# Own tokens before the weights, roots by power on GpSimd, and combine reductions by quarters

**Trace summary.** The page is one execution under the profiler, slowest core; times in us unless marked ns, Lnnn a source line. Parts: engine busy times, 40 slices in busy tenths (PEclk is TensorE's granted clock), DMA queues, the critical chain, the costliest instruction groups (busy, mean ns, idle before and its releaser), DMA issues.

```text
span 429.9 us, 6571 instructions; the slowest of 8 cores (424.6 to 429.9 us)
## 1 busy us (share of the span) xinstructions
PE 380.4 (88%) x1848; PEld 236.1 (55%) x1848; DVE 332.8 (77%) x913; ACT 297.5 (69%) x764; POOL 274.8 (64%) x260
## 2 busy tenths in 40 slices
PE   0486598999997998799999979999999998999996
PEld 0344355556664654466556647665556655666543
DVE  1269956977888799957999797986968898858951
ACT  1486869798984867459676957589659879644650
POOL 2337564658667959878599948898596927234420
PEclk9999979999998999889999998999999999999999
DMA  7950610000100010000100010000100000220000
GB/s 192 307 114 2 195 45 1 2 2 0 45 0 2 1 44 1 2 0 1 43 2 1 2 43 2 0 2 2 42 2 0 2 1 2 98 100 2 0 0 26
DMA packets 5774, 14.20 MB, mean 33 GB/s; under 512 B 478, under 2 KB 2654, under 8 KB 5100
## 3 DMA queue, kind: packets, MB, share of 16 engines
q1 hardware_dynamic: 5164, 12.74, 10.0%
q10 hardware_dynamic: 576, 1.05, 0.9%
HBM read 13.50 MB, written 0.26 MB: 32 GB/s over the span
## 4 chain that ended last, share of the span: by engine, by line
PE 32%; DVE 18%; ACT 18%; POOL 17%; issue 11%; DMA 3%; DVEq 0%; SPq 0%; ACTq 0%; POOLq 0%
PE ps_x L434 10%; POOL disp L331 8%; PE ps_a L450 4%; POOL comb L343 4%; DVE csum L980 3%; DVE gmax L896 3%; POOL disp L318 3%; PE ps_out L563 3%; DMA w_raw<-w 3%; ACT disp L681 3%; ACT e L715 2%; PE ps_l L138 2%; PE ps_l L137 2%; PE ps_l L139 2%; DVE disp L903 2%
## 5 line engine op out<-in xcount | busy, mean ns | idle before, releaser
L331 POOL TENSOR_TENSOR disp<-disp,dinv 128x512 f32<-128x512 f32 x128 | 136.1, 1063 | 116.2 <-DVE dinv L918 114.9
L434 PE MATMUL ps_x<-disp,xn 128*128 128x512 f32 x256 | 138.3, 624 | 10.6 <-POOL disp L331 5.9
L681 ACT ACTIVATE disp<-disp 128x512 f32<-128x512 f32 x128 | 80.5, 629 | 36.6 <-POOL disp L318 34.0
L910 DVE TENSOR_REDUCE dsum<-disp 128x16 f32<-128x512 f32 x128 | 86.5, 676 | 23.3 <-ACT disp L681 23.1
L137 PE MATMUL ps_l<-phiT,xT 128*128 128x512 f32 x128 | 99.5, 777 | 1.5 <-DVE disp L903 1.4
L715 ACT ACTIVATE e<-e,neg_max 128x256 f32<-128x256 f32 (+1 forms) x128 | 56.7, 446 | 20.3 <-DVE neg_max L954 20.1
L896 DVE TENSOR_REDUCE gmax<-ps_l 128x16 f32<-128x512 f32 x72 | 47.8, 664 | 17.7 <-PE ps_l L139 17.3
L434 PEld LDWEIGHTS ps_x<-disp,xn 128*128 128x128 f32 x256 | 41.6, 193 | 28.8 <-issue 14.3
L138 PE MATMUL ps_l<-phiT,xT 128*128 128x512 f32 x128 | 51.4, 401 | 0.0
L139 PE MATMUL ps_l<-phiT,xT 128*128 128x512 f32 x128 | 50.9, 398 | 0.0
L903 DVE TENSOR_TENSOR disp<-ps_l,gmax 128x512 f32<-128x512 f32 x72 | 49.1, 682 | 0.0
(11 more groups left out here) (121 smaller groups left out, 648.9 us busy)
## 6 DMA issues: line engine op xcount, KB each, us to landing
w_raw<-w SPq DMA_DIRECT2D x8, 448.0 KB, 3.5
phi_raw<-expert_w SPq DMA_DIRECT2D x2, 1024.0 KB, 6.2
phi_last<-expert_w SPq DMA_DIRECT2D x2, 1024.0 KB, 8.9
xn<-x SPq DMA_DIRECT2D x1, 1792.0 KB, 16.0
phi_last<-phi_end ACTq DMA_DIRECT2D x4, 256.0 KB, 9.4
phi_raw<-phi_tb SPq DMA_DIRECT2D x4, 256.0 KB, 9.9
eb<-expert_b SPq DMA_DIRECT2D x4, 256.0 KB, 12.4
xn<-x SPq DMA_DIRECT2D x1, 256.0 KB, 7.4
```

The costliest lines, as they stand in the source:

```text
L331: nc.gpsimd.tensor_tensor(part, part, dinv[:, n % R, :].unsqueeze(2).to_broadcast([P, EB, NP_]), ALU.mult).then_inc(d_norm, 1)
L434: pe.matmul(ps_x[:, 0, :], xn[:, t, :], disp[:, n % R, :], start=opens(n), stop=closes(n)).then_inc(xt_mm, 1)
L681: nc.scalar.activation(part, part, ACT.Exp).then_inc(d_exp, 1)
L910: nc.vector.tensor_reduce(dsum[:, n % R, :], by_expert(disp[:, n % R, :]), AX.X, ALU.add).then_inc(d_sum, 1)
```

**Old kernel.**

| What | Before |
| --- | --- |
| Time, median of 3 runs (range) | 432.68 us (431.83 to 433.07) |
| The profiled execution, its own time | 431.92 us |
| Its span on the slowest core (core 0) | 429.9 us |
| Spans of the eight cores | 424.6 to 429.9 us |
| Mean granted TensorE clock of the cores | 0.971 to 0.992; core 4 had 0.992 and a span of 425.0 us |
| Busy share: TensorE, VectorE, ScalarE, GpSimd | 88%, 77%, 69%, 64% |
| Maximum of a combine tile (VectorE, 2048 elements per token) | 4 of median 3710 ns |
| Sum of a combine tile (VectorE, 2048 elements per token) | 4 of median 3776 ns |
| Table loads of ScalarE | 8 of 1283 ns |
| Last table load of the end, and the end of VectorE's last small operation before it | 416.66 to 417.94 us, and 417.85 us |

**Task.**

```python
def _L0_attn_ref(x, Wq, Wk, Wv, Wo, lq1, lk1, lq2, lk2):
    D_MODEL = 128
    N_HEADS = 16
    D_HEAD = 64
    LAMBDA_INIT = 0.8
    B, S, D = x.shape
    h, dh = (N_HEADS, D_HEAD)
    q = (x @ Wq).reshape(B, S, 2, h, dh)
    k = (x @ Wk).reshape(B, S, 2, h, dh)
    v = (x @ Wv).reshape(B, S, 2, h, dh)
    ...
    lam = jnp.exp(jnp.dot(lq1, lk1)) - jnp.exp(jnp.dot(lq2, lk2)) + LAMBDA_INIT
    ...
    s1 = jnp.where(causal, s1, neg_inf)
    s2 = jnp.where(causal, s2, neg_inf)
    a1 = jax.nn.softmax(s1, axis=-1)
    a2 = jax.nn.softmax(s2, axis=-1)
    o = jnp.einsum('bhst,bthd->bshd', a1, v1) - lam * jnp.einsum('bhst,bthd->bshd', a2, v2)
    o = o.reshape(B, S, h * dh) * (1.0 - LAMBDA_INIT)
    return o @ Wo

def _L0_ffn_ref(x, phi_w, phi_b, expert_w, expert_b):
    ...
    logits = (jnp.einsum('tzd,ed->tze', x, phi_w) + phi_b).reshape(t, z, n, p)
    D = jax.nn.softmax(logits, axis=3)
    C = jax.nn.softmax(logits, axis=2)
    X_tilde = jnp.einsum('tznp,tzd->npd', D, x)
    X_tilde = jnp.clip(X_tilde, -33000.0, 65000.0)
    mu = jnp.mean(X_tilde, axis=-1, keepdims=True)
    var = jnp.mean(jnp.square(X_tilde - mu), axis=-1, keepdims=True)
    X_tilde = (X_tilde - mu) * jax.lax.rsqrt(var + LN_EPS)
    X_tilde = jnp.tanh(X_tilde)
    Y_tilde = jnp.einsum('npd,ndH->npH', X_tilde, expert_w) + expert_b[:, None, :]
    Y = jnp.einsum('tznp,npH->tzH', C, Y_tilde)
    return Y
x = L0_attn_x
xn = _layernorm(x, axis=-1)
x = x + _L0_attn_ref(xn, ...) + _L0_ffn_ref(xn, ...)
```

**Change tried.** The loads are put in another order: the own tokens first, then the part of the weights for queries and keys, the rest of the weights later; the first quarter of the dispatch weights goes by ScalarE's queue, and the other tokens come in two parts. ScalarE normalises two of the four own tiles and VectorE the other two, before the weights are converted. Two of the four first projections are made after the first logits. ScalarE's square roots are gone: GpSimd raises the variance to the power -0.5, and VectorE refines that with one Newton step. The other tiles' layer norm is made in two batches, at steps 8 and 18. The maximum and the sum of the combine are each taken in four pieces, at four steps, and the pieces are then reduced to one.

```diff
-LN_STEP = 8
+LN_BATCHES = {8: range(OWN, 4 * OWN), 18: range(4 * OWN, NTT)}
...
+C_MAX, C_SUM = [(-1, 4), (-1, 6), (-1, 7), (0, 0)], [(0, 7), (1, 0), (1, 1), (1, 2)]
 C_SUB, C_EXP = [(0, 1), (0, 2), (0, 3), (0, 4)], [(0, 6), (0, 7), (1, 0), (1, 1)]
 C_NORM, C_OUT = [(1, 3), (1, 4), (1, 6), (1, 7)], [(2, 4), (2, 6), (2, 7), (3, 7)]
...
-STATS_STEP = {n: range(OWN + 7 * (n - 4), OWN + 7 * (n - 3)) for n in range(4, 8)}
+STATS_STEP = {**{n: range(OWN * (n - 3), OWN * (n - 2)) for n in (4, 5, 6)},
+              **{n: range(4 * OWN + 2 * (n - 9), 4 * OWN + 2 * (n - 8)) for n in range(9, 17)}}
...
+        NLN = 5
...
             sp.dma_start(xn[:, 0:OWN, :], x[:, 0:OWN, :]).then_inc(x_in0, 16)
-            sp.dma_start(phi_raw[:, quarter(0)], phi_tb[:, quarter(0)]).then_inc(phi_in[0], 16)
-            load_weights(0)
+            sp.dma_start(w_raw[:, 0, 0:W_QK], w[0, :, 0:W_QK]).then_inc(w_in[0], 16)
             sp.dma_start(lq[:], lqk.partition_broadcast(P)).then_inc(lqk_in, 16)
             for j in range(1, NQ):
                 sp.dma_start(phi_raw[:, quarter(j)], phi_tb[:, quarter(j)]).then_inc(phi_in[j], 16)
-            sp.dma_start(xn[:, OWN:, :], x[:, OWN:, :]).then_inc(x_in1, 16)
+                sp.dma_start(phi_last[:, quarter(j)], phi_end[quarter(j)].partition_broadcast(P)).then_inc(phi_in[j], 16)
+                if j == 1:
+                    sp.dma_start(w_raw[:, 0, W_QK:], w[0, :, W_QK:]).then_inc(w_rest_in, 16)
+            sp.dma_start(xn[:, OWN:4 * OWN, :], x[:, OWN:4 * OWN, :]).then_inc(x_in1, 16)
+            sp.dma_start(xn[:, 4 * OWN:, :], x[:, 4 * OWN:, :]).then_inc(x_in2, 16)
...
+            def inverse_roots(tiles, step, ready, done):
+                part = slice(tiles[0], tiles[-1] + 1)
+                pool.wait_ge(step, ready)
+                nc.gpsimd.tensor_tensor(first[:, part], var[:, part], power[:].to_broadcast([P, len(tiles)]), ALU.pow
+                                        ).then_inc(done, 1)
...
             nc.gpsimd.memset(f32(xT[0][P - 32:, columns(0)]), 1.0).then_inc(ones_set, 1)
             nc.gpsimd.memset(f32(xT[1][P - 32:, columns(0)]), 0.0).then_inc(ones_set, 1)
             pool.wait_ge(ones_set, 2)
+            nc.gpsimd.memset(power[:], -0.5).then_inc(power_set, 1)
+            pool.wait_ge(power_set, 1)
+            inverse_roots(range(OWN), ln, 1, ln_pow)
+            subtract_last_row(0)
             split_projections(0)
-            subtract_last_row(0)
             for n in range(LAST_STEP):
                 for j in range(1, NQ):
                     if n == PHI_SUB_STEP[j]:
                         subtract_last_row(j)
                 normalise(n - 2)
                 subtract_max(n)
+                for k, (at, batch) in enumerate(LN_BATCHES.items()):
+                    if n == at:
+                        inverse_roots(batch, ln, NLN * (k + 1) + 1, ln_pow)
+                if n == E_STEP:
+                    inverse_roots(FIRST_SLOTS, ln2, 1, ln2_pow)
...
+            inverse_roots(LAST_SLOTS, ln2, NLN + 1, ln2_pow)
...
             transpose_tokens(0, 0)
-            for i, k in enumerate((1, 2, 0, 1)):
+            for i, k in enumerate((1, 2)):
                 project(0, i, k)
             logits(0)
+            project(0, 2, 0)
...
+                if n == 0:
+                    project(0, 3, 1)
...
             def apply_norm(g):
-                act.wait_ge(ln, NLN * (1 if g == 0 else 2))
-                for t in range(OWN * g, OWN * (g + 1)):
+                act.wait_ge(ln, NLN * (1 if g == 0 else 2 if g < 4 else 3))
+                for t in range(OWN * g, OWN * (g + 1) if g else OWN // 2):
                     nc.scalar.activation(xn[:, t, :], xn[:, t, :], ACT.Identity, bias=shift[:, t:t + 1],
                                          scale=rstd[:, t:t + 1]).then_inc(xn_done, 1)
...
-            for j in range(NQ):
-                act.dma_start(phi_last[:, quarter(j)], phi_end[quarter(j)].partition_broadcast(P)).then_inc(phi_in[j], 16)
+            act.dma_start(phi_raw[:, quarter(0)], phi_tb[:, quarter(0)]).then_inc(phi_in[0], 16)
+            act.dma_start(phi_last[:, quarter(0)], phi_end[quarter(0)].partition_broadcast(P)).then_inc(phi_in[0], 16)
             act.wait_ge(warm, 1)
-            nc.scalar.activation(spare[:], spare[:], ACT.Sqrt)
-            act.wait_ge(ln, 1)
-            nc.scalar.activation(root[:, 0:OWN], var[:, 0:OWN], ACT.Sqrt).then_inc(ln_root, 1)
+            nc.scalar.activation(spare[:], spare[:], ACT.Exp)
+            apply_norm(0)
             split_projections(0)
-            apply_norm(0)
             tokens_high(0, 0)
             split_phi(0)
-            for i, k in enumerate((1, 2, 0, 1)):
+            for i, k in enumerate((1, 2)):
                 take_projected(0, i, k)
...
                 copy_logits(n)
-                if n == LN_STEP:
-                    act.wait_ge(ln, NLN + 1)
-                    nc.scalar.activation(root[:, OWN:], var[:, OWN:], ACT.Sqrt).then_inc(ln_root, 1)
+                if n == 0:
+                    take_projected(0, 2, 0)
+                    take_projected(0, 3, 1)
...
@@ -823,6 +841,7 @@
...
-                if n == E_STEP:
-                    slot_root(range(SLOTS_A), 0)
...
-            nc.scalar.activation(root[:, 0:1], var[:, 0:1], ACT.Sqrt)
             output_high_part(NU - 1)
-            slot_root(range(SLOTS_A, NQ), 1)
...
-            def rstd_of(tiles, step, root_done, base, roots):
+            def variances(tiles, step):
 
                 part = slice(tiles[0], tiles[-1] + 1)
                 dve.drain()
@@ -862,17 +877,18 @@
                     nc.vector.bn_aggr(mv[:, t, :], stats[:, t, :])
                 dve.drain()
                 nc.vector.tensor_scalar(var[:, part], mv[:, part, 1], EPS, None, ALU.add).then_inc(step, 1)
-                dve.wait_ge(root_done, roots)
-                nc.vector.reciprocal(quot[:, part], root[:, part]).then_inc(step, 1)
+
+            def rstd_of(tiles, step, base, power, powers):
+                part = slice(tiles[0], tiles[-1] + 1)
+                dve.wait_ge(power, powers)
+                nc.vector.scalar_tensor_tensor(out=half[:, part], in0=first[:, part], scalar=-0.5, in1=first[:, part],
+                                               op0=ALU.mult, op1=ALU.mult).then_inc(step, 1)
                 dve.wait_ge(step, base + 2)
-                nc.vector.tensor_tensor(quot[:, part], quot[:, part], var[:, part], ALU.mult).then_inc(step, 1)
+                nc.vector.tensor_tensor(half[:, part], half[:, part], var[:, part], ALU.mult).then_inc(step, 1)
                 dve.wait_ge(step, base + 3)
-                nc.vector.tensor_tensor(quot[:, part], quot[:, part], root[:, part], ALU.add).then_inc(step, 1)
+                nc.vector.scalar_tensor_tensor(out=rstd[:, part], in0=half[:, part], scalar=1.5, in1=first[:, part],
+                                               op0=ALU.add, op1=ALU.mult).then_inc(step, 1)
                 dve.wait_ge(step, base + 4)
-                nc.vector.tensor_scalar(quot[:, part], quot[:, part], 0.5, None, ALU.mult).then_inc(step, 1)
-                dve.wait_ge(step, base + 5)
-                nc.vector.reciprocal(rstd[:, part], quot[:, part]).then_inc(step, 1)
-                dve.wait_ge(step, base + 6)
                 nc.vector.scalar_tensor_tensor(out=shift[:, part], in0=mv[:, part, 0], scalar=-1.0, in1=rstd[:, part],
                                                op0=ALU.mult, op1=ALU.mult).then_inc(step, 1)
                 dve.wait_ge(step, base + NLN)
...
-            def combine_max(t):
+            def combine_max(t, j):
                 dve.wait_ge(lg_copy, (NQ - 1) * OWN + t + 1)
-                nc.vector.tensor_reduce(cmax[:, t, :], by_slot(comb[:, t, :]), AX.X, ALU.max).then_inc(c_max, 1)
-
-            def combine_sum(t):
-                dve.wait_ge(c_exp, NQ * (t + 1))
-                nc.vector.tensor_reduce(csum[:, t, :], by_slot(comb[:, t, :]), AX.X, ALU.add).then_inc(c_sum, 1)
-                dve.wait_ge(c_sum, t + 1)
-                nc.vector.reciprocal(csum[:, t, :], csum[:, t, :]).then_inc(c_inv, 1)
+                wait(dve, c_max, t)
+                nc.vector.tensor_reduce(cmax_by_quarter[:, j, :], by_slot(comb[:, t, quarter(j)]), AX.X, ALU.max
+                                        ).then_inc(c_max_part, 1)
+                if j == NQ - 1:
+                    dve.wait_ge(c_max_part, NQ * (t + 1))
+                    nc.vector.tensor_reduce(cmax[:, t, :], cmax_by_quarter[:].rearrange("p q s -> p s q"), AX.X, ALU.max
+                                            ).then_inc(c_max, 1)
+
+            def combine_sum(t, j):
+                dve.wait_ge(c_exp, NQ * t + j + 1)
+                wait(dve, c_sum, t)
+                nc.vector.tensor_reduce(csum_by_quarter[:, j, :], by_slot(comb[:, t, quarter(j)]), AX.X, ALU.add
+                                        ).then_inc(c_sum_part, 1)
+                if j == NQ - 1:
```

(71 more changed lines are left out.)

**Forecast.** It saw three losses, at the start (4 us), the other tokens' layer norm (4) and the combine reductions (6), plus under 0.5 at the end: about 14 us, taken as 13 as the slowest core sets the time; 420 us, range 411 to 428.

**After the run.** Run time went down by 2.2%.

| What | Before | After |
| --- | --- | --- |
| Time, median of 4 runs (range) | 432.88 us (431.83 to 433.62) | 422.66 us (421.87 to 425.36) |
| Ratio, 95% interval | | 0.9775 (0.9751 to 0.9799) |
| The profiled execution, its own time | 431.92 us | 422.98 us |
| Its span on the slowest core | 429.9 us | 421.1 us |
| Mean span of the eight cores | 427.7 us | 418.4 us |

A forecast was written before the change was run, and what follows sets the result against it.

The forecast's parts named there:

- the combine by quarters: Combine reductions: eight long ones, each holding VectorE 3.71 us while TensorE stands 2.53, cut in four; 6 us gained.
- The start: Before the first logits: tokens loaded first and two projections moved later start the dispatch about 5 us sooner; counted 4 us.
- the layer norm of the other tokens: Its stage: idle time and clock cost up to 6 us; table loads, aggregations and half the early statistics leave; 4 us gained.
- its case of a slower kernel: Dispatch steps wait on slow GpSimd power and on VectorE's 32 short reductions: 437 us; chance of slower 0.06.
- The end: Kernel end: the root leaves ScalarE, but VectorE's small operations lasted about as long as the table load; under 0.5 us gained.

**Why the prediction was right, and where it was not.**

The kernel took 422.66 us; 420 was predicted, with 411 to 428 as the range. The total was near, but its terms were not: one was too small, one had the wrong sign. "Steps" are the 128 steps of the dispatch, each one tile of tokens by one quarter of the slots, counted from 0.

**The main cause is the combine by quarters.** The long maximum and sum of each tile of own tokens held VectorE for 3.7 us without a break, TensorE then ran dry, and on most cores its clock fell. With this part alone the kernel took 421.27 us against 433.54; with all of the change but this part it took 434.69. With the same short pieces one right behind the other it took 439.78, TensorE waited 3.08 us at the first maximum and the granted clock of that stage was 0.86 again. So it is the unbroken block and not the amount of work: VectorE's time in these reductions rose from 29.8 to 34.9 us.

The prediction named this mechanism, the wait and the clock, but sized it at 6 us, as several of the eight reductions would already hide behind a full TensorE. Between steps 20 and 92 it was 10.65 us (2.06 up to step 44 and 8.59 behind it, means of eight cores). None of the eight was wholly hidden: with the quarters alone, the steps around the first two maxima and the third sum became 7.8 us shorter, those around the five others 3.6 us. In steps 44 to 92 most of the gain is not clock. A core that was at the low level as long before as after (3.41 us) still gained 6.1 us there; one whose time at the low level fell from 10.24 to 3.41 us gained 9.3.

**The start** was counted as 4 us and gave 2.83. That own tokens ahead of the weights, and two projections moved behind the first logits, bring the logits forward by about 5 us was right: 4.78 on average. Two things were left out. The path from landed tokens to their scale grew by 1.57 us on six of the eight cores, by the power on GpSimd (1.03 us, where the root took 0.21) and a first Newton operation that lasted 1.22 us beside a GpSimd operation, and 0.16 us without one. And the matmuls behind the first logits ran at the low level of the clock (0.63 us each, against 0.39 before). How the lost time falls on these and on the two late projections was not tried apart.

**The step that failed is the layer norm of the other tokens**, "I count 4 us". Steps 0 to 20 became 2.88 us longer. The prediction counted on less idle time and a better clock in this stage, since table loads, a burst of aggregations and half the early statistics leave it. Two of ScalarE's table loads did leave it, and with fewer statistics in the first steps, steps 0 to 4 became 1.62 us shorter. But the clock hardly changed: on core 0 it was at the low level for 6.83 us of this stage before and after, only two steps later, and over the eight cores for 8.11 and 6.83 us of steps 0 to 20. And steps 4 to 20 became 4.5 us longer, 2.4 of them in steps 15 to 18, around the second batch. GpSimd is slow at the power, 2.27 us for 12 numbers per partition and 2.90 for 16, and takes it up only behind its other work, 3.8 and 3.0 us after the variances were ready on core 0; VectorE stood 3.06 and 3.38 us for it. The prediction had a slow power in its case of a slower kernel but not in its sum.

With the roots of the other tokens and of the slots on ScalarE again, and one batch in place of two, the kernel took 417.62 us: steps 0 to 44 went from 136.27 to 132.98. How this falls on the powers, the two batches and the places of the statistics was not tried apart; that the powers are most of it is inferred from the waits of VectorE and not shown. ScalarE's table loads, 1.28 us each, were a small price. The Trainium skill, "ScalarE: Activation LUTs", section "Table sets: the hidden batching unit", has exp and tanh in one set and the square root in another. This agrees with one load in the changed kernel and eight before.

**The end** was counted as under 0.5 us gained; it lost 0.34, and steps 92 to 127 lost 0.90, where 12 roots of the slots are made. The table load of 1.28 us did leave the path, but the power of 1.01 us stands ahead of VectorE's chain, where the root took 0.20 us and the load ran beside the chain.

The sum of the prediction was 14 us, cut to 13, since a core with a nearly full clock was hardly faster. The parts measured are 10.65 and 2.83 us gained and 4.1 lost (2.88, 0.90, 0.34), 9.4 in the mean span. The combine was sized 4.65 us too low; the start was 1.17 and the layer norm 6.88 us too high, and the slots' roots and the end cost 1.24 us where a small gain stood. That the total came near is partly luck, as these errors cancelled in part.

**What to carry to other kernels.**

An engine that feeds many short steps should not be held by one long operation, even one that costs less in sum: cut it and put other work between the pieces, since pieces in a row gained nothing here. Price such a block at the wait it makes and at the matmuls behind it that run at the lower clock. Before a small operation goes to an engine that looks idle, look for what stands ahead of it in that engine's order and for who waits for it; a table load beside a chain is cheaper than a slow operation in it.

**What the hardware showed.**

- GpSimd's power goes by the elements: 1.01 us for 4 per partition, 2.27 for 12, 2.90 for 16, about 0.16 us for each further one. Its multiplication of 512 per partition took 1.06 us.
- VectorE operations on a handful of elements lasted 1.0 to 1.7 us beside a GpSimd operation, in place of 0.16 to 0.2, and ended with it or shortly behind.
- Four reductions of a quarter cost 3.87 us in a row and 0.37 for the last one, against 3.71 for the long one. The kernel with the pieces in a row took 3.9 us more in steps 44 to 92, where six such blocks stand, than the same kernel with the long reductions.
- A further 3.41 us at the lower level of the clock cost 1.1 to 1.8 us of time. In steps 44 to 92 of the kernel before, the core with 3.41 us at this level took 141.57 us, the three with 6.83 took 143.3 and the four with 10.24 took 144.7 to 144.9; of the kernel after, the two with none took 134.4 and the six with 3.41 took 135.5.
